# Transposing the softmax's powers as float32r, and the routed bias as one block-diagonal product per half

### What is the reference?

```python
# attention
weights = jax.nn.softmax(jnp.clip(scores, -100.0, 100.0), axis=-1)   # scores = Q K^T / sqrt(128)
x = x + jnp.einsum('bqk,bkd->bqd', weights, V)                        # Q from layernorm(x); K, V from the context
# experts (8 of them, the 2 of highest router probability count)
topk_w, topk_idx = jax.lax.top_k(jax.nn.softmax(logits), 2)
gu = jnp.einsum('th,ehn->ten', flat, gate_up_proj) + gate_up_bias
act = (clip(gu[..., I:], -7, 7) + 1.0) * (gate * jax.nn.sigmoid(gate * 1.702))
down = jnp.einsum('tei,eih->teh', act, down_proj) + down_bias
out = x + (take_along_axis(down, topk_idx) * topk_w).sum(axis=1)
```

### Which lines change?

The powers' transposes now read `pr_bits`, a float32r tensor laid at a fixed offset of SBUF so that it covers the same bytes as `pr`, and their identity is `ident_r`, a float32r copy that VectorE makes near the start; the PSUM output is written through a float32r name too. The other transposes keep float32.

For the routed bias, the four tiles of a half are padded from 24 to 32 columns (GpSimd writes zeros there once), so that one transpose of 128 x 128 turns them all, and one product of 128 rows with 512 columns makes the bias of the half; its moving operand is block-diagonal, built on the host as 128 x 512 (256 KB in place of 12 KB). VectorE's split of that operand now works on 128 x 512 and stands behind the second expert's weight split, in the attention stage, where it stood behind the routing weights of half 0 before.

```diff
@@ -60,6 +60,7 @@
 STEPS = 2 * EXPERTS
+TILE_ROWS = P // HALF
@@ -101,10 +102,10 @@
         dn_sb = sb("dn_sb", [P, EXPERTS * 2 * DIM])
-        db_sb = sb("db_sb", [3 * EXPERTS, DIM])
-        db_hi, db_turns = sb("db_hi", [3 * EXPERTS, DIM], F32R), sb("db_turns", [3 * EXPERTS, DIM])
-        db_parts = sb("db_parts", [3 * EXPERTS, DIM], F32R)
-        lo_row, hi_sign = sb("lo_row", [3 * EXPERTS, 1]), sb("hi_sign", [3 * EXPERTS, 1])
+        db_sb = sb("db_sb", [P, HALF * DIM])
+        db_hi, db_turns = sb("db_hi", [P, HALF * DIM], F32R), sb("db_turns", [P, HALF * DIM])
+        db_parts = sb("db_parts", [P, HALF * DIM], F32R)
+        lo_row, hi_sign = sb("lo_row", [P, 1]), sb("hi_sign", [P, 1])
@@ -138,6 +139,9 @@
         sc = sb("sc", [P, TPB, KEYS_EVEN])
+        ident_r = sb("ident_r", [P, P], F32R)
+
+        pr_bits = nc.alloc_sbuf_tensor_at("pr_bits", [P, 2, KEYS_EVEN], F32R, offset=(nc.sbuf_base + 31) // 32 * 32)
         pr = sb("pr", [P, 2, KEYS_EVEN])
@@ -161,8 +165,8 @@
         w_scaled = sb("w_scaled", [P, TILES * EXPERTS])
-        w_parts = sb("w_parts", [P, TILES, 3 * EXPERTS], F32R)
-        wT = sb("wT", [3 * EXPERTS, TILES * P], F32R)
+        w_parts = sb("w_parts", [P, TILES, TILE_ROWS], F32R)
+        wT = sb("wT", [P, 2 * P], F32R)
@@ -191,6 +195,7 @@
         const_ready = sem("const_ready")
+        ident_r_ready = sem("ident_r_ready")
         pad_ready = sem("pad_ready")
@@ -227,6 +232,7 @@
         w_parts_ready, db_parts_ready = sem("w_parts_ready"), sem("db_parts_ready")
+        parts_pad_ready = sem("parts_pad_ready")
         out_ready = sem("out_ready")
@@ -301,6 +307,7 @@
             nc.gpsimd.memset(e_base[:], E_BASE).then_inc(const_ready, 1)
+            nc.gpsimd.memset(w_parts[:, :, 3 * EXPERTS:TILE_ROWS].bitcast(F32), 0.0).then_inc(parts_pad_ready, 1)
             nc.gpsimd.memset(before[:], 1.0).then_inc(const_ready, 1)
@@ -502,7 +509,7 @@
                 act.wait_ge(wT_done, h + 1)
-                nc.scalar.activation(wT[:, h * HTOK:(h + 1) * HTOK], BIAS[h][0:3 * EXPERTS, :], ACT.Copy).then_inc(wT_copied, 1)
+                nc.scalar.activation(wT[:, h * P:(h + 1) * P], BIAS[h][:, 0:P], ACT.Copy).then_inc(wT_copied, 1)
@@ -758,8 +765,10 @@
                 dve.wait_ge(db_in, 16)
+                dve.wait_ge(const_ready, SETUP_CONSTS)
                 nc.vector.tensor_copy(db_hi[:], db_sb[:])
-                link(nc.vector.tensor_reduce(lo_row[:], ident[0:3 * EXPERTS, 2 * EXPERTS:3 * EXPERTS], AX.X, ALU.add))
+                lo_cols = ident[:].rearrange("p (t r) -> p t r", r=TILE_ROWS)[:, :, 2 * EXPERTS:3 * EXPERTS]
+                link(nc.vector.tensor_reduce(lo_row[:], lo_cols, AX.XY, ALU.add))
                 link(nc.vector.tensor_scalar(hi_sign[:], lo_row[:], -2.0, 1.0, ALU.mult, ALU.add))
@@ -786,6 +795,8 @@
             normalise(xn, x_sb, mv, rstd, 0, TPB, rstd_ready, 1, xn_ready)
+            dve.wait_ge(const_ready, 3)
+            nc.vector.tensor_copy(ident_r[:], ident[:]).then_inc(ident_r_ready, 1)
             keys0_lo(0)
@@ -830,6 +841,8 @@
                     split_w_lo(b, b)
+                    if b == 1:
+                        split_down_bias()
             last = BATCHES - 1
@@ -889,7 +902,6 @@
             route_weights(0)
-            split_down_bias()
             clip_ups(0, 0, 0)
@@ -1049,13 +1061,14 @@
                 bank, before_it = pt_use(n, g)
+                pe.wait_ge(ident_r_ready, 1)
                 pe.wait_ge(p_ready, n + 1)
...
                     rows = P if t < KT_FULL else K_REST
-                    ins = nc.tensor.transpose(T[bank][0:rows, (t - t0) * P:(t - t0 + 1) * P],
-                                              pr[:, n % 2, t * P:t * P + rows], ident[:])
+                    ins = nc.tensor.transpose(T[bank][0:rows, (t - t0) * P:(t - t0 + 1) * P].bitcast(F32R),
+                                              pr_bits[:, n % 2, t * P:t * P + rows], ident_r[:])
                 ins.then_inc(t_done[bank], 1)
@@ -1183,21 +1196,17 @@
             def transpose_weights(h):
+
+                pe.wait_ge(parts_pad_ready, 1)
                 pe.wait_ge(w_parts_ready, h + 1)
-                for t in range(HALF):
-                    ins = nc.tensor.transpose(BIAS[h][0:3 * EXPERTS, t * P:(t + 1) * P],
-                                              w_parts[:, h * HALF + t, :].bitcast(F32), ident[:])
-                ins.then_inc(wT_done, 1)
+                nc.tensor.transpose(BIAS[h][:, 0:P], w_parts[:, h * HALF:(h + 1) * HALF, :].rearrange("p t r -> p (t r)").bitcast(F32),
+                                    ident[:]).then_inc(wT_done, 1)
...
                 pe.wait_ge(wT_copied, h + 1)
-                for t in range(HALF):
-                    n = h * HALF + t
-                    ins = nc.tensor.matmul(BIAS[h][:, t * DIM:(t + 1) * DIM], wT[:, n * P:(n + 1) * P], db_parts[:],
-                                           start=True, stop=True)
-                ins.then_inc(db_done, 1)
+                nc.tensor.matmul(BIAS[h][:], wT[:, h * P:(h + 1) * P], db_parts[:], start=True, stop=True).then_inc(db_done, 1)
@@ -1254,6 +1263,11 @@
     ctxT[:, :, KT_FULL * P:KEYS] = ctx[:, KT_FULL * P:].transpose(0, 2, 1)
+
+    db_blocks = np.zeros((HALF, TILE_ROWS, HALF, DIM), np.float32)
+    for t in range(HALF):
+        db_blocks[t, 0:3 * EXPERTS, t] = np.concatenate([L0_ffn_down_bias] * 3)
+    db_blocks = db_blocks.reshape(P, HALF * DIM)
     arrays = {
@@ -1264,7 +1278,7 @@
         "in_rows": a(np.concatenate([L0_xattn_bv, L0_ffn_router_bias])),
-        "in_gu": a(L0_ffn_gate_up_proj), "in_dn": a(L0_ffn_down_proj), "in_db": a(np.concatenate([L0_ffn_down_bias] * 3)),
+        "in_gu": a(L0_ffn_gate_up_proj), "in_dn": a(L0_ffn_down_proj), "in_db": db_blocks,
     }
```

### What does the profiler show before the change?

One profiled execution on the slowest core, in us unless ns is written; L12 is line 12 of the kernel. 1 busy time (PEld: TensorE's weight loads), 2 busy tenths in 40 slices (PEclk: granted clock), 3 DMA queues, 4 the chain that ended last, 5 costly groups with the idle time before them and its releaser, 6 DMA issues.

```text
span 149.9 us, 2936 instructions
## 1 busy us (share of the span) xinstructions
PE 144.9 (97%) x970; PEld 131.8 (88%) x970; DVE 116.2 (78%) x359; ACT 89.6 (60%) x150; POOL 33.2 (22%) x36
## 2 busy tenths in 40 slices
PE   7999899999999999999999999999999999999992
PEld 7978899999999999989888989888888889887992
DVE  1599869295969596876699998999886789866973
ACT  3477698839394645668875547754466644586340
POOL 1664869043506200300059200000000000000000
PEclk9999999999999999999999999999999999999999
DMA  4999999940000000000000000000000000000022
GB/s 116 358 358 337 384 394 397 343 130 5 2 0 0 4 0 0 0 7 0 0 0 4 0 0 0 0 2 4 0 0 2 0 0 0 0 0 4 0 70 70
DMA packets 6104, 11.21 MB, mean 75 GB/s; under 512 B 432, under 2 KB 3660, under 8 KB 6092
## 3 DMA queue, kind: packets, MB, share of 16 engines
q1 hardware_dynamic: 5804, 10.86, 20.9%
q10 hardware_dynamic: 288, 0.20, 0.5%
HBM read 10.53 MB, written 0.52 MB: 74 GB/s over the span
## 4 chain that ended last, share of the span: by engine, by line
PE 88%; DVE 5%; ACT 2%; issue 1%; POOL 1%; DVEq 0%
PE T L1178 18%; PE O L1073 14%; PE S L967 13%; PE S L968 13%; PE S L969 13%; PE T L1057 7%; PE S L974 3%; DVE sc L611 2%; ACT pr L410 1%; POOL rstd L292 1%; PE M L1003 1%; PE M L1096 1%; PE M L1086 1%; PE M L984 1%; DVE x L952 0%
## 5 line engine op out<-in xcount | busy, mean ns | idle before, releaser
L489 ACT ACTIVATE keysT_sb<-S,gate_bias 128x512 f32<-128x512 f32 x32 | 22.0, 688 | 28.6 <-PE S L969 27.8
L967 PE MATMUL S<-x_hi,w_hi 128*128 128x512 f32 x64 | 26.8, 419 | 0.0
L1073 PE MATMUL O<-pT,ctx_sb 128*128 128x128 f32 (+1 forms) x208 | 25.9, 275 | 0.2 <-ACT pT L418 0.2
L418 ACT ACTIVATE pT<-T 128x512 f32<-128x512 f32 (+1 forms) x32 | 15.4, 513 | 17.9 <-PE T L1057 17.9
L968 PE MATMUL S<-x_lo,w_hi 128*128 128x512 f32 x64 | 25.2, 394 | 0.0
L969 PE MATMUL S<-x_hi,w_lo 128*128 128x512 f32 x64 | 25.2, 394 | 0.0
L1073 PEld LDWEIGHTS O<-pT,ctx_sb 128*128 128x128 f32 (+1 forms) x208 | 24.6, 192 | 0.6 <-ACT pT L418 0.5
L611 DVE TENSOR_SCALAR_CACHE_REDUCE sc<-S,clip_hi 128x400 f32<-128x400 f32 (+1 forms) x32 | 18.9, 630 | 7.0 <-PE S L969 6.6
L495 ACT ACTIVATE up<-S,up_bias 128x512 f32<-128x512 f32 x32 | 22.0, 688 | 0.2
L838 DVE TENSOR_SCALAR up<-up 128x512 f32<-128x512 f32 x32 | 13.6, 424 | 9.4 <-ACT up L495 9.3
L328 POOL TENSOR_TENSOR ct_lo<-keysT_sb,ct_hi 128x400 fp32r<-128x400 f32 (+1 forms) x12 | 13.1, 1120 | 14.2 <-ACT ct_hi L401 11.6
(11 more groups left out here) (140 smaller groups left out, 224.7 us busy)
## 6 DMA issues: line engine op xcount, KB each, us to landing
ctx_sb<-in_ctx SPq DMA_DIRECT2D x4, 768.0 KB
keysT_sb<-in_ctxT SPq DMA_DIRECT2D x3, 801.0 KB, 10.2
gu_sb<-in_gu SPq DMA_DIRECT2D x1, 2048.0 KB, 16.8
pT<-in_ctxT SPq DMA_DIRECT2D x3, 200.0 KB, 3.3
x_sb<-in_x SPq DMA_DIRECT2D x2, 192.0 KB, 5.1
out_x<-xn SPq DMA_DIRECT2D x1, 256.0 KB, 2.3
out_x<-xn SPq DMA_DIRECT2D x2, 128.0 KB, 1.9
pT<-in_ctxT SPq DMA_DIRECT2D x1, 201.0 KB, 4.0
```

The lines of the kernel that those rows point to most:

```text
L418: nc.scalar.activation(pT[0:rows, t0:t0 + m, :].rearrange("p t q -> p (t q)"), T[bank][0:rows, 0:m * P], ACT.Copy).then_inc(t_free[bank], 1)
L489: nc.scalar.activation(gate[:, k % 2, ih, :], S[2 * ih][:], ACT.Silu, bias=gate_bias[:, bass.ds(col + ih, 1)], scale=ALPHA).then_inc(silu_ ...
L967: nc.tensor.matmul(dst, a_hi, b_hi, start=True, stop=False)
L1073: ins = nc.tensor.matmul(O[:, q * P:(q + 1) * P], ctx_sb[b][0:rows, t, :], pT[0:rows, t, :], start=(t == 0), stop=(t == KT - 1))
```

### What were the times without the change?

| what | before |
|---|---|
| median of 3 runs | 151.86 us (151.79 to 151.92) |
| the profiled execution | 151.7 us, its span in the trace 149.9 us |
| TensorE matmul (PE) busy | 144.9 us, 97% of the span, granted clock 0.998 |
| VectorE (DVE) busy | 116.2 us, 78% |
| ScalarE (ACT) busy | 89.6 us, 60% |
| share of PE in the chain that ended last | 88% |
| transposes of the powers (line 1057) | 104 instructions, 15.1 us busy, 274 ns each |
| bytes moved by DMA | 11.21 MB, nearly all in the first 9 of 40 slices of the span |

### Did it help?

Change in run time: -0.96%.

The changed kernel takes 150.14 us (median of 4 runs, 150.06 to 150.28) where the kernel before took 151.82 us in the same session. The ratio is 0.9904, with a 95% interval of 0.9875 to 0.9932: about 1% faster, 1.7 us, where 5.7 us were forecast.

What follows compares the result with a forecast made beforehand. The prediction took TensorE as the bound, with 88% of the chain that ended last. It summed 151.9 - 5.0 (transposes) - 1.1 (bias) + 0.4 (added VectorE work) = 146.2 us, range 144.8 to 151.3 us.

Steps and rivals of the forecast that it cites:

- one pass of 0.055 us per transpose, with the weight load keeping up: Transposes of the powers: float32r takes one pass in place of two, 104 x 0.055 = 5.7 us removed.
- the sum's term of 5.0 us: Transposes of the powers: the part of the 5.7 us saving that lies on the chain that ended last, about 5.0 us.
- this limit among its rivals: Transposes of the powers: loading float32r weights sets the pace, 0.11 us stays, about 151.2 us; inside "faster" (0.88), no own chance.
- The sign it gave for it: Evidence for float32r weight loading setting the pace: a float32r product of only 16 columns still takes 0.26 us.
- the waits that follow have room: Behind the transposes of the powers: waits for exponentials and copies of the transposed powers have room for the 5.0 us saving.
- the wide split stands where VectorE waits for TensorE: Bias split on 512 columns, VectorE: about 1.5 us in TensorE's shadow; 0.4 us counted with the identity copy.
- The bias's term: Routed bias: fewer transposes and products save about 0.7 us per half, 1.4 us in all, counted as 1.1 us.
- The slower case: Float32r transposes at 0.147 us each: 3.8 us more, less 0.7 us from the bias, 155.0 us; slower by over 0.2%: 0.07.

### Why was the prediction wrong: the direction right, the transposes nearly three times too large?

**The main cause of the gain.** TensorE was the bound (97% busy) and got less to do: 2.1 us less for the 104 transposes of the powers and 1.2 us less for the bias, of which 1.5 us came through between the first transposes of the powers and the last group of down products, a time that leaves the changing length of the start out. The kernel with only the transposes changed took 149.91 us against 151.80 us (ratio 0.9917), and the one with only the bias changed 150.82 us (0.9956). In that stretch the transposes alone save 1.20 us, the bias alone 0.65 us, both together 1.50 us. The transposes of the powers are the larger part of the gain, but a small one beside what was forecast.

**Step that failed: one pass of 0.055 us per transpose, with the weight load keeping up.** The prediction took half of float32's 0.11 us for each of the 104 transposes and summed 5.7 us, of which 5.0 us on the chain. The pass did become short: some float32r transposes start only 58 to 67 ns apart. But the weight load does not keep up. In the changed kernel the loads of these transposes start mostly 84 to 88 ns apart, for 109 ns in float32, and the next one follows after 56 ns where only 65 columns are loaded while 128 still move. In float32 those 65 columns changed nothing. The pace of the float32r transposes thus follows the load and not the columns that move, and one load takes about 141 ns from start to end in both types. The changes between float32 and float32r cost some of the gain again, since the first float32 product behind a group takes 160 to 180 ns to the next, for 112 ns before. What is left is 0.02 us each, 2.1 us in all, and the sum's term of 5.0 us measured 1.20 us in the kernel with the transposes alone. The prediction had this limit among its rivals, but with the pace staying at 0.11 us; it lay in between. The sign it gave for it, 0.26 us for a product of 16 columns, is the duration of one; such products start 0.11 us apart. The Trainium skill, "TensorE: Matmul & The Clock Gate", section "Back-to-back issue gap", says that the spacing in a stream of weight loads and matmuls is set by both of them, and gives about 81 ns for 128 columns; the trace comes near it, with its 86 ns. By the skill's figure in place of float32's 109 ns the 104 transposes would have been worth an estimated 2.9 us.

**Step that failed: the waits that follow have room.** The prediction named the exponentials and the copies. Those nearly had it: in the changed kernel TensorE's matmuls wait 0.2 us for exponentials and 0.3 us for copies (0.2 us for copies before). What had none was the chain of the second layernorm: residual, statistics, GpSimd's power of 1.44 us, normalisation, and then TensorE's transposes of the result. TensorE waits on it for 0.40 us in the first batch and 0.73 us in the third. The sign stood in the trace of the kernel before: the matmuls had no wait there, but the weight load of these transposes waited 0.32 us for the same result in the first batch. When the root was not waited for in either kernel, the change was worth 2.54 us instead of 1.50 us between the first transposes of the powers and the last down products: 1.0 us of the saving ended on this chain. By the starts of the instructions it is 1.2 us, as 0.2 us stay lost there without the root. About 0.7 us of that is owed to what stood ahead of the chain, which is the next point; the rest, 0.16 to 0.22 us in each of three batches, comes with a faster TensorE alone, as the kernel with only the transposes changed shows.

**Step that failed in its place, not its size: the wide split stands where VectorE waits for TensorE.** The estimate of 1.5 us of work was near (it is 2.0 us), and 0.4 us was counted as its price with the copy of the identity. But VectorE's gap at that place had been 1.29 us, so the split pushed back the clipping of the scores and, behind it, the second layernorm of the third batch. With the split moved behind the routing weights of half 0, where VectorE was idle for 2.7 us, the time from the first transposes of the powers to the last down products fell by 0.69 us, with a total of 149.81 us (151.29 us for the kernel before in the same session); with four of its five operations taken out it fell by 0.68 us. So the place of the split cost 0.7 us, half as much as the whole change gained in that stretch. On top of the transposes the bias's part was worth 0.30 us with the split where it was put, and 0.99 us with it moved.

**The bias's term held as TensorE time.** Forecast were 1.1 us, with less than the full 0.7 us in half 0 for other waits close by. One transpose and one product of 512 columns in place of four and four gave 0.33 us in half 0, where a wait for VectorE behind the product took 0.46 us, and 0.9 us in half 1, in the kernel with the bias alone. Of this 0.27 us was lost at the third step of the experts, where VectorE has six microseconds of work without a gap (the cause there was not tested), and 0.32 us was taken by the split.

**The sum, restated.** By the starts of the instructions 2.1 us of transposes and 1.2 us of bias make 3.3 us. From the first transposes of the powers to the last group of down products TensorE's busy time fell by 3.1 us (129.0 to 125.9 us), its idle time rose by 1.6 us (0.6 to 2.2 us), and 1.5 us were left. Of the 3.3 us, 1.2 us were lost around the second layernorm (0.7 us of it by the split) and 0.27 us at the third step of the experts; some 0.3 us more are spread over small waits that were not followed up. The range of 144.8 to 151.3 us held the time, but the predicted gain of 5.7 us was more than three times what came (1.7 us). The slower case, at 0.147 us per transpose, did not come: the pace fell. Its 0.147 us was no pace either. The four products behind its 0.59 us start 163, 115, 110 and 200 ns before what follows them, so only the borders of the group were slow. What is not settled is why a float32r load of 128 columns is paced at 86 ns; no kernel with other column counts was run, and the reading rests on the eight blocks of 65 columns.

### What carries over to other kernels?

Price a short matmul by the pace of the slower of its two halves, the weight load and the pass of the moving columns: making the pass cheaper leaves the load, and a type that changes from one instruction to the next costs at the border. In a kernel where one engine is 97% busy, list the chains that end just before that engine needs them, with their slack, before counting a saving, and look at the waits of the weight loads too, which show a tight chain before the matmuls do: here a chain through three engines with no slack took 1.0 us. And put added work of another engine in its largest gap, read from the timeline; moving 2.0 us of work from a gap of 1.3 us to one of 2.7 us was worth 0.7 us.

### What did the runs show of the hardware that was not expected?

- The weight loads of float32r transposes of 128 x 128 are paced at 86 ns and those of float32 ones at 109 ns, with the clock at its upper level (2.4 GHz, granted share 1.0) in both; with 65 loaded columns the next load follows after 56 ns in float32r and still after 109 ns in float32.
- Behind a group of float32r transposes the first float32 product takes 160 to 180 ns to the next, for 112 ns behind float32 transposes. In the groups of five, the first float32r transpose starts 31 ns after the float32 product ahead of it and is itself followed only after 142 ns; the two together are 173 ns, for 221 ns in float32.
- The duration of one transpose hardly tells of this: 272 ns in float32 and 248 ns in float32r. The Trainium skill, "TensorE: Matmul & The Clock Gate", section "Part 4: PE-mode transpose", gives about 275 ns for a bf16 one in a kernel, most of it the latency of reading SBUF. The trace's float32 duration agrees with that figure, while the pace is less than half of it.
